# Layer 1's attention: four row buffers, separate places for the columns of pieces 3 and 4, and tiles 8 to 11 normalised during layer 0's last fc2 products

## The edit

Piece 1's rows keep two row buffers; the later pieces go round four, two of them in the place of piece 1's columns. The columns of the third and fourth piece (`late_columns`) get places of their own in the area of the MLP's hidden values, so their copy no longer waits until an older piece's projections are done. Tiles 6 to 11 are normalised by VectorE among the last four fc2 products of layer 0 (before: 6 and 7 there, 8 to 11 in steps 0 and 1); tiles 8 and 9 are turned at the end of that chunk, 10 and 11 just before the first scores. Tiles 12 to 15 come at steps 2 and 3 (before 4 and 5). The rows of the third piece come at steps 3 to 5 (before 4 to 6), those of the fourth at 6 to 8 (before 8 to 10); the first piece's values are turned at step 0 (before 1).

```diff
+        def column_parts(t):
+
+            return mlp_hs[t % 4] if t < 4 or 8 <= t < 12 else hs[t % 2]
...
-        rows_out_sb = [free5[:, 512 * i:512 * (i + 1)] for i in range(2)]
+        rows_out_sb = [f[:, 512 * i:512 * (i + 1)] for f in (free5, free[:, 1728:2752]) for i in range(2)]
...
-        TILES_AT = {0: (8, 9), 1: (10, 11), 4: (12, 13), 5: (14, 15)}
+        MORE_TILES = {0: (6, 7), 1: (8, 9), 2: (10, 11)}
+        HIGH_AT = {2: (6,), 3: (7,), 5: (8, 9), 6: (10, 11)}
+        TURN_67 = 3
+        TILES_AT = {2: (12, 13), 3: (14, 15)}
         ROWS_AT = {0: [(1, 3), (1, 4)], 1: [(1, 5), (1, 6)]}
-        for i in range(2, NPIECE):
+        for i, first in ((2, 3), (3, 6)):
             for late, ms in enumerate(((0, 1, 2), (3, 4), (5, 6))):
-                ROWS_AT[4 * i - 4 + late] = [(i, m) for m in ms]
-        TURN_V_AT = {1: [(0, a) for a in range(4)], 3: [(1, 0), (1, 1)], 4: [(1, 2), (1, 3)]}
+                ROWS_AT[first + late] = [(i, m) for m in ms]
+        TURN_V_AT = {0: [(0, a) for a in range(4)], 3: [(1, 0), (1, 1)], 4: [(1, 2), (1, 3)]}
...
+        late_columns = [free2[:, 2560 * i:2560 * (i + 1)].bitcast(F16).rearrange("p (k n) -> p k n", k=5)
+                        for i in range(2)]
+
         def piece_columns(i):
 
-            return h2T if i == 1 else hT_p
+            return (hT_p, h2T, *late_columns)[i]
+
+        def row_buffer(n):
+
+            return n % 2 if n < MT else n % 4
+
+        def stores_of(u, n):
+
+            return sum(row_buffer(m) == u for m in range(n))
...
-                    if l == 0 and last and i in (1, 2):
-                        t = i + 5
-                        normalise(0, t, t % 2, NT + t, 2 * NT + t, 0, 0)
-                        low_part(0, t % 2, NT + t)
+                    if l == 0 and last:
+                        for t in MORE_TILES.get(i - 1, ()):
+                            low_part(0, t % 2, NT + t, column_parts(t))
+                        for t in MORE_TILES.get(i, ()):
+                            normalise(0, t, t % 2, NT + t, 2 * NT + t, t // TB, 0)
...
                 act.wait_ge(rows_mm, n + 1)
-                if n > 1:
-                    act.wait_ge(rows_out[n % 2], 16 * (n // 2))
+                if stores_of(row_buffer(n), n):
+                    act.wait_ge(rows_out[row_buffer(n)], 16 * stores_of(row_buffer(n), n))
...
-                if t % PT_ == 0 and t > PT_:
-                    act.wait_ge(rows_mm, MT * (1 if t == 2 * PT_ else 3))
...
                 for t in (6, 7):
                     take_columns(t, t)
+                for t in (8, 9):
+                    take_columns(t, t % 2)
                 for m in range(3):
                     take_rows(1, m)
+                for t in (10, 11):
+                    take_columns(t, t % 2)
...
-                        if m in (4, 6):
-                            t = 4 + m // 2
-                            high_part(0, t % 2, NT + t, 2)
+                        for t in HIGH_AT.get(m, ()):
+                            high_part(0, t % 2, NT + t, 2 if t < 8 else 8, column_parts(t))
                         take_rows(0, m)
...
                 for m in range(3):
                     rows_mms(1, m)
+                for t in (10, 11):
+                    turn(0, t % 2, NT + t, False, column_parts(t))
                 cell_scores(0)
...
-                        if i == 3:
+                        if i == TURN_67:
                             for t in (6, 7):
                                 turn(0, t, NT + t, False, hs[t % 2], 4)
+                        if i == 3:
+                            for t in (8, 9):
+                                turn(0, t % 2, NT + t, False, column_parts(t), 4)
```

More of the change, by code:

```diff
@@ L205, in hidden_blocks_kernel @@
         rows_mm, rows_taken, mixed_rows = sem("rows_mm"), sem("rows_taken"), sem("mixed_rows")
-        rows_out = [sem(f"rows_out{i}") for i in range(2)]
+        rows_out = [sem(f"rows_out{i}") for i in range(4)]
         q_in = [sem(f"q_in{i}") for i in range(2)]
@@ L584, in stored @@
             def stored(n):
-                for u in range(2):
-                    sp.wait_ge(rows_out[u], 16 * ((n + 1 - u) // 2))
+                for u in range(4):
+                    if stores_of(u, n):
+                        sp.wait_ge(rows_out[u], 16 * stores_of(u, n))
             def fetch_q(i):
@@ L1069, in subtract_maxima @@
                 dve.wait_ge(cell_mm, k + 1)
+                if k:
+                    dve.wait_ge(cell_sub, k)
                 nc.vector.tensor_reduce(cell_max, sums.rearrange("p c k t -> p c t k"), AX.X, ALU.max
@@ L1279, in take_rows @@
                 act.wait_ge(rows_mm, n + 1)
-                if n > 1:
-                    act.wait_ge(rows_out[n % 2], 16 * (n // 2))
+                if stores_of(row_buffer(n), n):
+                    act.wait_ge(rows_out[row_buffer(n)], 16 * stores_of(row_buffer(n), n))
                 orders = row_orders(m)
                 for first, end, order in orders:
-                    dst, src = rows_out_sb[n % 2][first:end], bank(2 + n % 2)[first:end]
+                    dst, src = rows_out_sb[row_buffer(n)][first:end], bank(2 + n % 2)[first:end]
                     if order != "q":
@@ L1299, in store_rows @@
                 act.wait_ge(rows_taken, n + 1)
-                nc.scalar.dma_start(qkv_rows[i, 126 * m:126 * m + height, :], rows_out_sb[n % 2][0:height, :]
-                                    ).then_inc(rows_out[n % 2], 16)
+                nc.scalar.dma_start(qkv_rows[i, 126 * m:126 * m + height, :], rows_out_sb[row_buffer(n)][0:height, :]
+                                    ).then_inc(rows_out[row_buffer(n)], 16)
             def take_columns(t, bk):
                 act.wait_ge(turned[0], NT + t + 1)
-                if t % PT_ == 0 and t > PT_:
-                    act.wait_ge(rows_mm, MT * (1 if t == 2 * PT_ else 3))
                 nc.scalar.activation(head_columns(t), bank16(bk, F16)[:, 0:5 * P].rearrange(
```

## What the kernel has to compute

```python
ada = silu(c) @ ada_w + ada_b
shift_msa, scale_msa, gate_msa, shift_mlp, scale_mlp, gate_mlp = split(ada, 6)
x = x + gate_msa * attention(modulate(layernorm(x), shift_msa, scale_msa), qkv_w, qkv_b, proj_w, proj_b)
x = x + gate_mlp * mlp(modulate(layernorm(x), shift_mlp, scale_mlp), fc1_w, fc1_b, fc2_w, fc2_b)
```

```python
qkv = (x @ qkv_w + qkv_b).reshape(n, t, 3, H, DH)
q, k, v = qkv[:, :, 0], qkv[:, :, 1], qkv[:, :, 2]
attn = softmax(einsum('nthd,ntkd->nthk', q * DH ** -0.5, k))
out = einsum('nthk,ntkd->nthd', attn, v).transpose(0, 2, 1, 3).reshape(n, t, d)
```

## The kernel as it stood

| | |
|---|---|
| median time of 3 runs | 930.15 us |
| profiled execution | 931.98 us, span 930.2 us |
| mean granted TensorE clock | 0.958 of full speed |
| TensorE matmuls busy | 798.9 us (86%) |
| VectorE busy | 650.0 us (70%) |
| ScalarE busy | 533.1 us (57%) |
| GpSimd busy | 269.5 us (29%) |
| stores of projected rows to memory | 24 of 252.0 KB among the 28 |

### Profiler output for the unedited kernel

How to read it: one execution, slowest core, us unless ns; L and a number is a source line. 1 busy time by engine, 2 the same in 40 slices (tenths; PEclk the granted TensorE clock), 3 DMA queues, 4 the chain that set the end, 5 groups by cost and what they waited for, 6 DMA issues and landing times. The chain is left out here.

```text
span 930.2 us, 16682 instructions
## 1 busy us (share of the span) xinstructions
PE 798.9 (86%) x6096; PEld 367.5 (40%) x6096; DVE 650.0 (70%) x1273; ACT 533.1 (57%) x751; POOL 269.5 (29%) x347
## 2 busy tenths in 40 slices
PE   1568989899998999998886999999878885999996
PEld 0334222222222222222234466557445553666554
DVE  4849798988888888889328664674398788844521
ACT  4433676767777777777875724663457624545640
POOL 4220111213453411010016247232133346421122
PEclk9979899999999999999999899999999986999998
DMA  8202000111102010000300020103755530000000
GB/s 231 61 24 74 14 27 27 27 45 45 45 15 78 14 33 19 21 15 8 98 9 9 1 78 2 39 1 106 171 135 120 155 66 18 10 8 26 25 26 26
DMA packets 52127, 45.35 MB, mean 49 GB/s; under 512 B 23898, under 2 KB 41236, under 8 KB 52055
## 3 DMA queue, kind: packets, MB, share of 16 engines
q1 hardware_dynamic: 47613, 36.35, 15.2%
q10 hardware_dynamic: 4442, 8.04, 2.7%
HBM read 27.66 MB, written 9.46 MB: 40 GB/s over the span
## 5 line engine op out<-in xcount | busy, mean ns | idle before, releaser
L902 DVE TENSOR_REDUCE row_max<-ps 128x1 f32<-128x512 f32 x512 | 322.5, 684 | 59.5 <-PE ps L1628 58.5
L1389 ACT ACTIVATE probs<-ps 128x1024 f32<-128x1024 f32 x256 | 248.5, 1018 | 53.7 <-PE ps L1655 53.0
L1628 PE MATMUL ps<-stack_area 54*128 54x512 f16 x512 | 150.3, 388 | 26.9 <-DVE row_max L902 21.6
L1667 PE MATMUL ps<-probs,mlp_area 128*32 128x512 f32 x1024 | 137.1, 608 | 0.4 <-ACT probs L1389 0.4
L1655 PE MATMUL ps<-stack_area 56*128 56x512 f16 x512 | 110.1, 384 | 9.6 <-ACT probs L1389 9.3
L1757 PE MATMUL ps<-mlp_area,w_fc 128*128 128x512 f16 x504 | 113.7, 386 | 1.8 <-issue 0.9
L1778 PE MATMUL ps<-w_fc,mlp_area 128*128 128x288 f16 x864 | 109.4, 289 | 4.6 <-DVE mlp_area L1042 4.6
L1628 PEld LDWEIGHTS ps<-stack_area 54*128 54x128 f16 x512 | 37.0, 93 | 191.2 <-DVE row_max L902 175.7
L1430 ACT ACTIVATE mlp_area<-ps 128x512 f32<-128x512 f32 x72 | 42.9, 595 | 100.4 <-PE ps L1757 98.1
L1778 PEld LDWEIGHTS ps<-w_fc,mlp_area 128*128 128x128 f16 x864 | 84.6, 99 | 28.2 <-DVE mlp_area L1042 3.9
L719 POOL TENSOR_SCALAR neg_scaled<-neg_max 128x16 f32<-128x16 f32 x16 | 4.1, 254 | 292.6 <-DVE neg_max L909 292.6
(11 more groups left out here) (162 smaller groups left out, 1107.9 us busy)
## 6 DMA issues: line engine op xcount, KB each, us to landing
qkv_rows<-part_area ACTq DMA_DIRECT2D x24, 252.0 KB
stack_area<-tokens SPq DMA_DIRECT2D x124, 36.0 KB
x_sb<-in_x SPq DMA_DIRECT2D x4, 576.0 KB, 7.3
w_raw<-in_L_cond_W_fc SPq DMA_DIRECT2D x4, 576.0 KB
tokens<-qkv_rows SPq DMA_DIRECT2D x64, 36.0 KB
v_sb<-qkv_rows SPq DMA_DIRECT2D x16, 144.0 KB
w_raw<-in_L_cond_fc_w SPq DMA_DIRECT2D x4, 576.0 KB
out<-x_sb SPq DMA_DIRECT2D x4, 576.0 KB, 3.0
```

What stands on the lines that cost most here:

```text
L902: nc.vector.reduce_max(row_max[:, p % 2, t, j, half:half + 1], bank(bk), AX.X).then_inc(max_done, 1)
L1389: nc.scalar.activation(probs[:, n % 2, 2 * c:2 * c + 2, :].rearrange("p h n -> p (h n)"), ps[:, 2 + 2 * c:4 + 2 * c, :].rearrange("p b n - ...
L1628: nc.tensor.matmul(bank(bk), stacks[rows, p % RING, 0, t * P:(t + 1) * P], stacks[rows, p % RING, 1, half * 512:(half + 1) * 512], start=T ...
L1667: mm = nc.tensor.matmul(bank(6)[at:at + VW, :], v_pad[:, TB * (p // BPAIR) + n, 2 * (p % BPAIR) + j, :], probs[:, n % 2, 2 * c + j, :], st ...
```

## On the chip

Faster: a run takes 1.4% less time than it did.

| | before | changed |
|---|---|---|
| median | 930.19 us (927.6 to 930.45, 4 runs) | 917.1 us (914.7 to 918.29, 4 runs) |
| ratio | | 0.9862, 95% interval 0.9835 to 0.9889 |
| profiled execution, its span | 931.98 us, 930.2 us | 916.52 us, 914.4 us |
| mean granted TensorE clock | 0.958 | 0.967 |
| TensorE, VectorE, ScalarE, GpSimd busy | 798.9, 650.0, 533.1, 269.5 us | 792.0, 649.9, 533.5, 269.9 us |

The kernel became 13.1 us faster, where 11 us had been forecast. No engine has less work: VectorE, ScalarE and GpSimd are as busy as before to 0.4 us, and TensorE runs as many matmuls (6096) in 6.9 us less, at a higher mean clock.

What follows compares the result with a forecast made beforehand. TensorE was not the only limit up to the thirteenth score product, idle 18.2 us between 652 and 745 us. Gains of 16 to 17 us less the costs gave net 11 us: 919 us, range 912 to 927.

Steps and rivals of the forecast that it cites:

- three gains: Up to the thirteenth score product: buffers 4.0 us, tiles and values most of 5.4, earlier rows 7.3; together 16 to 17 us.
- 5 to 6 us of costs: Against the gains: transposes before the first scores 1 us, piece 2's keys about 3, steps 9 and 10 1 to 2.
- Four buffers take away TensorE's 4.0 us of waiting for evictions: Layer 1's row projections: evictions wait for stores out of two buffers; four remove TensorE's 4.0 us of idle time.
- The first weights were spread late because VectorE was crowded: First attention steps: moving four tiles and the first values' turning off VectorE's crowded stretch saves most of 5.4 us.
- The 7.3 us of waiting for keys go when the rows come earlier: Pieces 3 and 4 projected one and two steps sooner: 7.3 us should go, the longest wait, 3.8, before the thirteenth scores.
- Two tiles' transposes ahead of the first scores cost 1 us: Before layer 1's first scores: two tiles' transposes now stand ahead of them, a cost of 1 us.
- The keys of the second piece, wanted sooner, cost about 3 us: Piece 2's keys will be wanted sooner than store and fetch deliver them, a cost of about 3 us.
- Steps 9 and 10 lose their projections: Attention steps 9 and 10: without projections VectorE sets their pace, a cost of 1 to 2 us.
- The last steps keep their length: From the thirteenth score product to the MLP: order and length stay the same.
- The strongest way to lose: More stores share DMA engines 0.75 busy, transfers land later, VectorE blocks on step 0's values: about 934 us; slower 0.06.

## Looking back

### Why the prediction was right

The kernel became 13.1 us faster (930.19 to 917.1 us, ratio 0.9862, 0.9835 to 0.9889); 11 us, 919 us, had been forecast. The forecast's three gains are all there, but not in the sizes and not quite by the ways it gave, so that the sum came out at 11 is in part luck.

The main cause: the row projections of the last two pieces now stand one and two steps earlier, so that their keys are back from memory when the ninth and the thirteenth score product want them. With these projections alone put back into their old steps the kernel took 926.99 us, 9.9 us more, and TensorE waited 4.06 and 3.86 us for the keys again. Two things make the earlier place possible or worth its price:

- The early tiles. With tiles 8 to 11 alone put back into steps 0 to 3 the kernel took 923.5 us, 6.4 us more, because TensorE waited 5.30 us in step 3 for the columns of the third piece. With the early tiles (and values) but two buffers and the old places of the rows it took 930.01 us (ratio to the kernel before 0.9995): alone they give nothing.
- The four row buffers. With two buffers in the changed kernel it took 921.57 us, 4.5 us more; with four buffers and the separate columns as the only change to the kernel before 925.42 us, 4.3 us less. This part pays alike with and without the rest.

Added one after another, and read at the start of the thirteenth score product in the profiles (115.5 us before, from the first fc2 product of layer 0's last chunk), the buffers and places bring 3.4 us (112.1), the early tiles and values 0.3 us more (111.8), and the earlier rows 8.0 us (103.8). The forecast had 4.0 for the buffers, most of 5.4 for the tiles and values, and 7.3 for the rows, less 5 to 6 us of costs.

The losses of undoing one part each (9.9, 6.4, 4.5 and none) come to 20.8 us, more than the 13.1 of the whole: the tiles and the rows are one chain, and each undone alone loses what the other had made possible.

Step by step, as the forecast had it:

- *Four buffers take away TensorE's 4.0 us of waiting for evictions.* Right in size (4.3 and 4.5 us), by luck: with the buffers and places alone 2.6 us of such waits stayed, and the gain came by way of the first weights, the next step.
- *The first weights were spread late because VectorE was crowded; tiles and values moved away from it bring them earlier, most of 5.4 us.* Half right. The first product with the values needs VectorE, which turns the weights, and ScalarE, which spreads half of them, and before the change the two came to it within 0.60 us of each other. The forecast left ScalarE out, which stood behind stores. It also took VectorE's idle time for room, where 6.25 us of it was a wait for a copy by ScalarE, which had stood behind a store. With the early tiles and values alone VectorE turned the weights 9.0 us sooner, as forecast, but ScalarE had waited 16.9 us for stores by the thirteenth scores, and the product came 1.4 us later. With the buffers and places alone, all tiles where they were, it came 4.8 us sooner, and VectorE was the last; with the whole change 6.5 us sooner. The first piece's values put back into step 1 cost nothing (915.61 us, ratio 0.9848 against 0.9862).
- *The 7.3 us of waiting for keys go when the rows come earlier.* Right: no such wait before the ninth and the thirteenth scores; both come back when the rows go back (4.06 and 3.86 us).
- *Two tiles' transposes ahead of the first scores cost 1 us.* Right: those scores start 33.1 us after the first fc2 product of the chunk before, for 32.0.
- *The keys of the second piece, wanted sooner, cost about 3 us.* Right in size, 3.30 us before the fifth score product. The forecast blamed store and fetch. It is the store, and what makes it late are loads that nobody needs yet: in the changed kernel the DMA engines are 0.99 busy from 660 to 668 us, and no packet of a store moves from 663.1 to 667.1 us while layer 1's fc2 bias and gates are loaded. With those keys' store issued 1.7 us sooner it landed no sooner, and the fifth scores stayed where they were (53.1 us for 53.0, from the first fc2 product of layer 0's last chunk). With the loads of the bias and gates out of that stretch as well, the store landed 4.4 us after its issue instead of 5.5, the fifth scores started at 49.5 us and the wait was gone. The loads alone were not tried.
- *Steps 9 and 10 lose their projections, and VectorE's chain costs 1 to 2 us there.* Low: TensorE waited 0.47 and 2.84 us there, 3.3 in all. Projections moved back into those steps didn't bring the time down (917.01 us): TensorE's waits for the spread weights behind 713 us were 15.9 us then, for 14.9.
- *The last steps keep their length.* Right: 43.2 us from the thirteenth scores to the last product with the values, 43.5 before, and between 42.5 and 44.4 in the other runs in which it was read.
- *The strongest way to lose, that stores and fetches land later on fuller DMA engines.* It did not decide: the engines were 0.79 busy for 0.75 from 658 to 684 us and 0.63 for 0.50 from 684 to 714 us, VectorE turned the values at 661.56 us without waiting for them, and of TensorE's waits for fetches only the new one for keys, 3.30 us, came up.

At the thirteenth scores the two profiles differ by 11.7 us, as good as the forecast's 11. The profiled spans differ by 15.8 us, of which 3.3 lie before and behind the attention, in work that is the same in both.

### What to carry to other kernels

An engine that works in program order and also stores its results hands every wait for a store on to everything behind it, so look at what stands behind it before another engine is blamed: here four buffers brought the first product with the values 4.8 us forward. Where an operation waits for two engines that come at almost the same time, the profile names one, and moving only that one gains nothing. When the last of a chain of results comes back through memory too late, move its first product, and see what must come earlier for that to be possible: here the tiles gave nothing alone and 6.4 us beneath the earlier rows. Loads that nobody needs yet don't belong in a stretch in which the DMA engines are full and a store and its fetch are waited for: with two of them moved, and a piece's rows projected earlier, a wait of 3.30 us went, though the kernel's time (914.17 us, ratio 0.9852 for 0.9862) can't be told from the change's.

### What the runs showed of the hardware

Stores and loads that two engines issue did not take turns here. In the changed kernel ScalarE issued stores at 664.20 and 666.34 us, and their first packet started at 667.18 us. From 663.1 us until then no packet of ScalarE's queue started; SyncE's queue moved, among others, the 384 packets of 1152 bytes of the bias and the gates, which started between 661.56 and 667.01 us. With the stores issued at 662.92 and 664.61 us the first packet started no sooner (667.60 us). With the two loads moved away it started 0.9 us after the issue (662.41 and 663.27 us). Why the stores' packets had to wait was not tried.

The Trainium skill, "DMA: Bandwidth & Descriptors" (Issuing engines are not separate DMA queues), says that transfers started by ScalarE, SyncE or GpSimd run on the same 16 DMA engines and interleave. That the engines are shared fits these traces; that the transfers interleave doesn't hold in this stretch. The same section of the Trainium skill says that the time a sequencer takes to start a transfer is usually small beside the transfer. Here it was not: in the changed kernel the four issues of the fifth product's keys took 2.69 us of SyncE's queue, and the product started 6.24 us after the first of them. The four issues of a piece's queries took 4.51 us there, and 1.54 us in the kernel before.

The MLP of layer 1, which the change doesn't touch, took 125.2 us in the profile before and 123.2 in the one after; over all the profiles the values gather near 123.1 and 124.9. In its last chunk TensorE waits for VectorE 2.08 us in both profiles, and in the 5 us that follow the granted clock differs: 0.68 of full speed in one, a mean between its two levels of 1.2 and 2.4 GHz, and 1.00 in the other, with 29 and 44 matmuls. The 15 matmuls are 1.7 us at the faster rate, most of the 2.0. The kernel before:

```profile
905.00:910.00 5.00, 2.92 (x18) 1.40 (x16) 2.08 (x3) 2.70 (x5) 0.00 (x0) 0.98 0.00 0
910.00:915.00 5.00, 5.00 (x29) 3.50 (x28) 0.46 (x1) 0.00 (x0) 0.00 (x0) 0.68 0.00 0
```

And the changed kernel:

```profile
891.00:896.00 5.00, 2.92 (x19) 1.51 (x17) 2.08 (x3) 2.51 (x5) 0.00 (x0) 1.00 0.01 2
896.00:901.00 5.00, 5.00 (x44) 3.99 (x42) 0.46 (x1) 0.00 (x0) 1.59 (x2) 1.00 0.00 0
```

Why the same idle time lowers the clock in one execution and not in the other wasn't tried. It is a reason not to read 2 us out of one profile.
